# The last tile's second choice first in a top-2 expert kernel, and scores ahead of a bias sum

**Trace summary.** One profiled execution on the slowest core, in us unless ns is written; L12 is line 12 of the kernel. 1 busy time (PEld: TensorE's weight loads), 2 busy tenths in 40 slices (PEclk: granted clock), 3 DMA queues, 4 the chain that ended last, 5 costly groups with the idle time before them and its releaser, 6 DMA issues.

```text
span 407.5 us, 7941 instructions
## 1 busy us (share of the span) xinstructions
PE 382.1 (94%) x2273; PEld 330.8 (81%) x2273; DVE 301.9 (74%) x730; ACT 177.5 (44%) x312; POOL 271.6 (67%) x308
## 2 busy tenths in 40 slices
PE   1999989989999999999999999999999999999990
PEld 0788879868898998988988877788888888888890
DVE  4777867978596896886988688777758576667663
ACT  1375494526535545455265446553222223333320
POOL 4643867993665966858659771699997750677770
PEclk9999999989999999999999999999999999999996
DMA  6880659758598697697685996887874722322255
GB/s 215 271 295 35 208 161 385 251 184 274 170 325 242 206 325 239 234 303 229 244 273 176 388 368 217 285 273 264 264 285 136 282 93 67 93 90 66 65 157 163
DMA packets 54006, 89.65 MB, mean 220 GB/s; under 512 B 4130, under 2 KB 34274, under 8 KB 52940
## 3 DMA queue, kind: packets, MB, share of 16 engines
q1 hardware_dynamic: 43432, 75.64, 55.7%
q10 hardware_dynamic: 8420, 7.72, 6.0%
q0 software_dynamic: 2112, 5.77, 4.7%
HBM read 56.24 MB, written 32.88 MB: 219 GB/s over the span
## 4 chain that ended last, share of the span: by engine, by line
PE 81%; DVE 9%; issue 4%; POOL 2%; DMA 1%; ACT 1%; ACTq 0%; DVEq 0%; POOLq 0%
PE ps L1320 30%; PE ps L1010 29%; PE ps L1214 6%; PE ps L1363 3%; PE ps L1216 3%; PE ps L1162 3%; DVE acc L1444 2%; PE ps L1295 2%; PE ps L1064 1%; DMA bias_rows<-in_L_gnn_bq 1%; PE ps L1172 1%; DVE probs L1601 1%; PE ps L1070 1%; PE ps L1071 1%; POOL expert_rows L627 1%
## 5 line engine op out<-in xcount | busy, mean ns | idle before, releaser
L603 POOL TENSOR_TENSOR lo<-raw,hi 128x512 fp32r<-128x512 f32 x60 | 78.3, 1336 | 54.9 <-DVE acc L1444 50.4
L1320 PE MATMUL ps<-weights,bT_hi 128*128 (+1 forms) x232 | 72.5, 393 | 0.0
L1010 PE MATMUL ps<-hi,w1T_lo 128*128 128x512 f32 x128 | 52.9, 413 | 1.1 <-DVE w1T_lo L1385 1.0
L1010 PE MATMUL ps<-hi,w1T_hi 128*128 128x512 f32 x128 | 50.9, 398 | 0.0
L1010 PE MATMUL ps<-lo,w1T_hi 128*128 128x512 f32 x128 | 50.6, 395 | 0.0
L1320 PE MATMUL ps<-weights,bT_lo 128*128 (+1 forms) x116 | 48.5, 418 | 1.5 <-issue 1.5
L1320 PEld LDWEIGHTS ps<-weights,bT_hi 128*128 128x128 f32 x232 | 43.7, 189 | 7.5
L1214 PE MATMUL ps<-v,pT_hi 128*128 128x256 f32 (+3 forms) x242 | 44.9, 287 | 0.7 <-DVE pT_lo L1385 0.7
L1444 DVE SCALAR_TENSOR_TENSOR acc<-raw,b1T,acc 128x512 f32<-128x512 f32 x48 | 42.0, 874 | 1.5
L1320 PE MATMUL ps<-weights,gT_hi 128*128 (+1 forms) x232 | 42.6, 281 | 0.0
L742 ACT ACTIVATE bT_hi<-ps 128x256 fp32r<-128x256 f32 x29 | 11.1, 383 | 69.7 <-PE ps L1295 43.9
(11 more groups left out here) (227 smaller groups left out, 961.5 us busy)
## 6 DMA issues: line engine op xcount, KB each, us to landing
expert_rows<-zeros SPq DMA_DIRECT2D x11, 1024.0 KB, 10.5
raw<-in_L_ffn_wg SPq DMA_DIRECT2D x8, 1024.0 KB, 6.7
raw<-in_L_ffn_wv SPq DMA_DIRECT2D x8, 1024.0 KB, 7.3
products<-ring SPq DMA_DIRECT2D x28, 256.0 KB, 6.3
landed<-products SPq DMA_DIRECT2D x7, 1024.0 KB, 8.0
adj_sb<-in_adj SPq DMA_DIRECT2D x10, 677.0 KB
bias<-biases SPq DMA_DIRECT2D x8, 640.0 KB, 5.7
w1raw<-in_L_ffn_w SPq DMA_DIRECT2D x8, 512.0 KB, 5.5
```

The costliest lines, as they stand in the source:

```text
L603: G.tensor_tensor(lo[j % RAWS][:, k, :], raw[j % RAWS][:, k, :], r32(hi[j % HIS][:, k, :]), ALU.subtract).then_inc(m_lo, 1)
L1010: last = nc.tensor.matmul(o, a, b, start=begins and n == 0, stop=ends and n == len(m) - 1)
L1320: last = nc.tensor.matmul(o, stationary[i][:, k, :], part(e, ats[j] + k * width, width), start=n == 0, stop=n == len(m) - 1)
```

**Starting point.**

- median of three runs: 407.39 us (407.34 to 408.42)
- the profiled execution's own time: 409.27 us
- its span in the profile: 407.5 us
- TensorE matmul busy: 382.1 us (94%)
- VectorE busy: 301.9 us (74%)
- GpSimd busy: 271.6 us (67%)
- ScalarE busy: 177.5 us (44%)
- mean granted TensorE clock: 0.984 of full speed

**Reference program.**

```python
x = x + softmax(q @ k.T / sqrt(D) + adj + adj) @ v      # q, k, v from layernorm(x)
xf = layernorm(x)
probs = softmax(xf @ router_w + router_b)
topk_p, topk_i = top_k(probs, 2)
h = einsum('td,edh->teh', xf, w1) + b1                   # 8 experts, D 256, H 512
gated = silu(h @ wg + bg) * (h @ wv + bv)
y = gated @ w2 + b2
x = x + sum over the two chosen experts of gate * y
```

**Modification.** The second choices are gathered in the order 10, 0, 1, ..., 9 instead of 0, 1, ..., 10. GpSimd adds the second choices of tiles 10 and 0 (before: 0 and 1), VectorE those of tiles 1 to 9 (before: 2 to 10). SyncE stores the last tile as 64 and 10 rows as soon as GpSimd has added it; ScalarE's queue stored its 74 rows at the end before. The other stores are tile 0, tiles 1 to 3, 4 to 7, and 8 and 9. In the step of tile 1, TensorE computes the scores of tile 1 before the bias sum, not after the half product and the third group of turned probabilities.

```diff
+    EVEN = LAST - LAST % 16
...
-            sp.wait_ge(pool_added, BY_POOL)
-            store_result(sp, 0, BY_POOL)
-            sp.wait_ge(added, PER)
-            store_result(sp, BY_POOL, BY_POOL + PER)
-            sp.wait_ge(added, TILES - 2 - BY_POOL)
-            store_result(sp, BY_POOL + PER, TILES - 2)
-            sp.wait_ge(added, TILES - 1 - BY_POOL)
-            store_result(sp, TILES - 2, TILES - 1)
-            sp.wait_ge(result_out, 16 * 5)
+            sp.wait_ge(pool_added, 1)
+            for a, b in ((0, EVEN), (EVEN, LAST)):
+                sp.dma_start(out[(TILES - 1) * P + a:(TILES - 1) * P + b, :], x1[a:b, TILES - 1, :]
+                             ).then_inc(result_out, 16)
+            sp.wait_ge(pool_added, BY_POOL)
+            store_result(sp, 0, BY_POOL - 1)
+            for t0, t1 in ((BY_POOL - 1, PER), (PER, 2 * PER), (2 * PER, TILES - 1)):
+                sp.wait_ge(added, t1 - BY_POOL + 1)
+                store_result(sp, t0, t1)
+            sp.wait_ge(result_out, 16 * 6)
...
-            order = [(k, t) for k in range(TOPK) for t in range(TILES)]
-            summed = [(0, t) for t in range(TILES)] + [(1, t) for t in range(BY_POOL)]
+            seconds = [TILES - 1, *range(TILES - 1)]
+            order = [(0, t) for t in range(TILES)] + [(1, t) for t in seconds]
+            summed = order[:TILES + BY_POOL]
...
-            act.wait_ge(added, TILES - BY_POOL)
-            act.dma_start(out[span(TILES - 1, LAST), :], x1[:LAST, TILES - 1, :]).then_inc(result_out, 16)
...
                 if s == 1:
+                    scores_of(s)
                     pe.wait_ge(bias_row_done, 2)
                 sum_bias(j, MIX)
...
-                if s < TILES:
+                if 1 < s < TILES:
                     scores_of(s)
...
-            for t in range(BY_POOL, TILES):
+            for t in range(BY_POOL - 1, TILES - 1):
                 add_second(t)
```

**Estimate beforehand.** The tail and the first attention tile, where TensorE sets the pace, were taken to matter. Last gather near 406.3 us, plus landing 3.1, addition 0.4, store 2.6 and close 0.4, gave 412.8 us, range 408.4 to 417.6 us; slower 0.83.

**Outcome.** Slower: a run takes 2.6% more time than it did.

The changed kernel took 417.73 us (median of four, 416.76 to 418.49) against 407.37 us for the kernel before, timed beside it. The ratio is 1.0256, 95% interval 1.0215 to 1.0298: 8.8 to 12.1 us slower.

What follows compares the result with a forecast made beforehand.

Steps and rivals of the forecast that it cites:

- the likeliest case: Tail: expert 7 fills three blocks, so the last gather starts near 406.3 us and the kernel ends at 412.8 us.
- The mechanism of that cost: Tail: the last tile's second-choice gather waits for every block of expert 7, 9 us later than 380.62; ten gathers follow.
- The number of blocks: Tail: experts 0 to 5 fill 14 blocks, expert 6 fills 8, expert 7 about 360 rows, three blocks.
- the price for four blocks: Tail: if expert 7 fills four blocks, the kernel's time is 417.4 us.
- The price for two blocks: Tail: if expert 7 fills two blocks, the kernel's time is 408.6 us.
- The gain at the end: End of the tail: storing the 74-row tile early removes the slow flow after about 404.5 us, minus 2.7 us.
- the prediction's sum: After the last gather's start: landing about 3.1 us, addition 0.4 us, two-tile store about 2.6 us, close 0.4 us.
- The scores ahead of the bias sum: First attention tile, TensorE: scores cover a later 0.3 us, but a copy wait opens about 0.4 us: near zero.

**Why the prediction was wrong.**

I predicted 412.8 us, between 408.4 and 417.6 us, and slower with a chance of 0.83. It is slower, but the likeliest case was too low by 5 us and the measured 417.73 us lies just above the range.

**The main cause of the loss** is a wait that the new order put in front of all second-choice gathers. The last tile's rows need every block of the last expert, and its gather, now first of the second choices, started at 393.96 us after 15.28 us of waiting for the 26th block's store, where tile 0's gather, which needs 23 blocks, started at 380.62 us before. From the 23rd block's store on, the tail of the kernel grew from 29.4 to 39.35 us. With that one wait taken away and everything else of the change kept, the kernel took 407.17 us beside 407.78 us for the kernel before, and its tail 26.9 us.

**The mechanism of that cost** was predicted rightly: the gather waits for the last block that holds rows, and the ten others follow at their old spacing (16.6 us from the first to the last, before and after).

**The number of blocks is the step that failed.** The price of the wait depends on how many blocks the last expert fills. The prediction read from the waits that experts 0 to 5 fill 14 blocks and expert 6 fills 8. Both hold. For expert 7 it estimated about 360 rows, three blocks, by taking half a block empty for every expert; redone, that working gives 340 rows (2,708, less 22 blocks of 128, plus 7 halves of 64). The reference's own routing of these inputs gives 303, 174, 168, 331, 203, 197, 906 and 426 rows: 14 and 8 blocks, and then four, as 426 is more than 3 x 128 = 384. The trace of the changed kernel shows the same: the gather starts 2.47 us after the 26th block's store. The estimate was 66 rows short as stated and 86 as redone; that crossed a block's edge and was worth the 4.6 us between the stores of the 25th and the 26th block. How unsure it was could be worked out beforehand: if each of the seven experts leaves any number from 0 to 127 rows empty, their sum scatters by about 98 rows (an estimate), and 45 rows above 340 were enough for a fourth block, a chance of about 0.3. The range ended 0.2 us above the price for four blocks, 417.4 us, and the scatter of the time around a case was left out.

That price was sound. It is a time in the span, where the kernel before ends at 407.5 us, so it says 9.9 us more; the tail grew by 9.98 us and the medians differ by 10.36 us. That it lies within 0.3 us of the measured 417.73 us is in part chance, as the execution behind the span of 407.5 us took 409.27 us, not the median. The price for two blocks, 408.6 us, was a slip: one block's spacing of 4.86 us below 412.8 us is 407.9 us. Nothing measured here turns on it.

**The gain at the end** was put at 2.7 us, for storing the last tile early. The size was near, but early was not what it took. With only that store split into 64 and 10 rows, still at the very end, the tail was 26.9 us, where kernels with the 74-row store had 29.4 and 28.9 us, and the kernel took 0.9964 of the time before (0.993 to 0.9998), 0.1 to 2.9 us less. With everything of the change kept but the last tile's wait, the tail was again 26.9 us, so storing it early added nothing. While the 74-row store ran almost alone, its queue did the work of 1.3 of 16 engines (7.9%), and it made 76 packets, 2 more than its rows, where a store of 128 rows makes 16 more. The Trainium skill, "DMA: Bandwidth & Descriptors", section "Why a DMA increments its semaphore by 16 and not by 1", puts 74 rows on two engines; the trace agrees with those 2 packets and 1.3 engines. The split store also moved to another queue, and no run separates the two.

**What came back after the last gather** was 4.4 us; the prediction's sum had 3.8 us (10.3 us before, 6.5 us after). The traces divide the 4.4 us. From the last gather to the end of VectorE's additions it was 4.39 us before and 3.30 us in the changed kernel: before, VectorE did its nine additions in one run after its last block's work, and in the changed kernel only one addition (0.48 us) follows the last landing. That is 1.1 us. From there to the end it was 5.88 us before, 3.44 us with only the last store split, and 2.60 us in the changed kernel. So 2.4 us are the split store, and 0.8 us are left for the other stores, which in the changed kernel are issued one by one as the additions finish. This division is read from one execution of each kernel; only the split store has a run of its own.

**The scores ahead of the bias sum** were predicted near zero. With that move alone the kernel took 1.0005 of the time before (0.9964 to 1.0047): TensorE idles 1.19 us for the scores' low part where it idled 0.99 us for the bias row's, and a wait of 0.36 us opens for ScalarE's copy, which the scores had hidden. The step grows by about 0.4 us, too little to be seen in the time of the kernel.

**What to carry to other kernels.**

Before an item is moved to the front of a serial queue, ask what it waits for: behind the item that needs the last producer's output, everything else waits too. Where such a need depends on the data, count it from the data or give each possible count its own price; a mean with a step function behind it (rows into blocks of 128) hides a whole step. And a store that is slow for its shape is mended by its shape: splitting 74 rows into 64 and 10 shortened the tail by 1.9 to 2.4 us, without any reordering.

**What the runs showed of the hardware.**

A store of 74 KB ended the kernel before: 60 of its 76 packets took 2.7 us with almost nothing beside them, where the stream of larger stores ahead of it moved over 300 GB/s.

The time from a block's store to the gather that waits for it was not constant: 2.47 us in the changed kernel, 3.48 us with the last tile gathered ninth. Nearly all of the difference is in the store itself, which landed in 1.70 us in the first and in 2.68 us in the second. In the first it had the DMA engines to itself; in the second two gathers, issued just before and just after it, were in flight. That they are the reason was not tried.

Kernels that do the same at the start did not start alike. The window of the first 45 us (busy time by engine, granted TensorE clock, DMA share, GB/s) of the kernel before and of the changed kernel without the last tile's wait:

```profile
0.00:45.00 45.00, 35.16 (x188) 30.02 (x189) 30.31 (x105) 21.75 (x44) 22.62 (x55) 0.96 0.59 200
```

```profile
0.00:45.00 45.00, 34.66 (x181) 29.61 (x182) 29.06 (x103) 20.69 (x41) 21.20 (x54) 0.92 0.58 197
```

The second execution had a mean granted clock of 0.92 in place of 0.96 of full speed and had done 181 matmuls by 45 us, not 188. Its first scores of the second tile came at 58.55 us, against 56.98 us in the kernel with only the scores moved. Whether the clock is the cause was not tried. A difference of 1.5 us from the first stage is as large as most effects in the tail here, which is why the tails were compared from the 23rd block's store on.
